# One 128x8 power for the norms of two groups in the last stage of a graph network kernel

### What does this kernel compute?

```python
edge_inputs = jnp.concatenate([node_features[src], node_features[dst], edge_features], axis=1)
h = edge_inputs @ W1 + b1
h = (h - mu) * jax.lax.rsqrt(var + LN_EPS) * ln_g + ln_b      # first norm
h = jax.nn.relu(h)
messages = (h @ W2 + b2) * jax.nn.sigmoid(edge_features @ gate_w + gate_b)
agg = jax.ops.segment_sum(messages, dst, num_segments=node_features.shape[0])
r = jax.nn.sigmoid(i_r + h_r)                                 # from agg @ W_ih.T and node_features @ W_hh.T
z = jax.nn.sigmoid(i_z + h_z)
n = jnp.tanh(i_n + r * h_n)
...
x = _layernorm(x + (1.0 - z) * n + z * node_features)         # second norm
```

### Which lines change?

The two GpSimd tensor_scalars that add the small term become adds on VectorE, one right behind the moments of each norm, into the two rows of one tile `vv[0][u]`. GpSimd does one power over both rows, for the second norm of group g-2 and the first norm of group g, and one semaphore (`rs1`) tells of both. In the first two groups only the first norm's row is there, and behind the last two groups only the second norm's. The shift and the second norm read row 1 of `rstd[0][u]`; the shift waits for the joint power of group g+2.

```diff
--- before.py
+++ after.py
@@ -436,8 +436,9 @@
         s1d = signals_by_buffer("w_in*16 x_in*16 x_st*16", E)
         s2 = signals("tr xt l_mm r_mm gelu rows_mm fg_mm sq2 mv1 rs1 xb y st2 mv2 var2 rs2 ends=trs shift x", E)
         s2d = signals_by_buffer("x_in*16 x_st*16", E)
-        s3 = signals("trs tr xt xt3 h_mm st1 mv1 var1 rs1 fg y relu gcol r_mm z_mm in_mm n_mm "
-                                       "r_gate=r_tanh z_gate=z_tanh rh ni n ya yb yt tr4 st2 mv2 var2 rs2 shift x", E)
+        s3 = signals("trs tr xt xt3 h_mm st1 mv1 var1 fg y relu gcol r_mm z_mm in_mm n_mm "
+                                       "r_gate=r_tanh z_gate=z_tanh rh ni n ya yb yt tr4 st2 mv2 var2 shift x", E)
+        s3.update(signals("rs1", E + 2))
         s3d = signals_by_buffer("x_in*16 tail_in*32 attr_in*16 gs_in*16", E)
 
         tails_in = signal("xd_in0", 32)
@@ -875,10 +876,24 @@
                     in_offset=bass.IndirectOffsetOnAxis(ap=tail_idx[:, h:h + 1].bitcast(U32), axis=0),
                 ).then_inc(tails_in.sem, 16)
 
+            def s3_power(g, u, use):
+                apart(pool, *s3["var1"](g + 1))
+                if isinstance(g, int) and g < U:
+                    pool.tensor_tensor(rstd[0][u][:, 0, :], vv[0][u][:, 0, :], neg_half[:, 0:G], ALU.pow).then_inc(s3["rs1"].sem, 1)
+                else:
+                    apart(pool, *s3["var2"](g - 1))
+                    pool.tensor_tensor(rstd[0][u][:, :, :], vv[0][u][:, :, :],
+                                       neg_half[:, :].rearrange("p (a b) -> p a b", a=2), ALU.pow).then_inc(s3["rs1"].sem, 1)
+
+            def s3_last_powers(g, u, use):
+                if isinstance(g, int) and g >= EDGE_GROUPS - U:
+                    pool.wait_ge(*s3["var2"](g + 1))
+                    pool.tensor_tensor(rstd[0][u][:, 1, :], vv[0][u][:, 1, :], neg_half[:, 0:G], ALU.pow).then_inc(s3["rs1"].sem, 1)
+
             def s3_step(at):
                 at(0, gather_src(3, x3_table, s3["trs"], range(0, G - 1)))
-                at(4, rsqrt(1, s3, 2, 1.0, LN_EPS))
-                at(2, rsqrt(0, s3, 1, 1.0, LN_EPS))
+                at(2, s3_power)
+                at(4, s3_last_powers)
                 at(0, gather_src(3, x3_table, s3["trs"], range(G - 1, G)))
                 at(4, scatter(3, out, bF, s3["x"]))
 
@@ -940,7 +955,7 @@
                     last = act.activation(bD[u][:, j, :], wide[u][:, j, :], ACT.Copy, scale=ratio[u][:, j:j + 1])
                 last.then_inc(nd["x2"].sem, 1)
 
-            def x_of(n, s, m, k, target, source, stored, root_=None):
+            def x_of(n, s, m, k, target, source, stored, root_=None, row=0):
 
                 def stage(g, u, use):
                     act.wait_ge(*s["shift"](g + 1))
@@ -950,7 +965,7 @@
                         reuse_dma(act, stored, u, use)
                     for j in range(G):
                         last = act.activation(target[u][:, j, :], source[u][:, j, :], ACT.Identity, bias=shifts[u][:, j:j + 1],
-                                              scale=(root_[u] if root_ else rstd[n][u][:, 0, :])[:, j:j + 1])
+                                              scale=(root_[u] if root_ else rstd[n][u][:, row, :])[:, j:j + 1])
                     last.then_inc(s["x"].sem, 1)
                 return stage
 
@@ -1094,7 +1109,7 @@
 
             def s3_step(at):
                 at(3, s3_gates)
-                at(4, x_of(1, s3, 2, 3, bF, [ps[u][3] for u in range(U)], None))
+                at(4, x_of(0, s3, 2, 3, bF, [ps[u][3] for u in range(U)], None, row=1))
                 at(3, s3_n)
                 at(3, s3_z)
                 at(2, s3_relu)
@@ -1982,6 +1997,19 @@
             dve.scalar_tensor_tensor(b2ih9[:, :, :], b9_low, third[:, 2:3], b9_sum, ALU.mult, ALU.add).then_inc(su["b9_done"].sem, 1)
 
 
+            def s3_variance(n, m, row):
+
+                def stage(g, u, use):
+                    dve.wait_ge(*s3[f"mv{m}"](g + 1))
+                    dve.tensor_scalar(vv[0][u][:, row, :], mv[n][u][:, :, 1], LN_EPS, None, ALU.add).then_inc(s3[f"var{m}"].sem, 1)
+                return stage
+
+            def s3_shift(g, u, use):
+                dve.wait_ge(*s3["rs1"](g + 3))
+                reuse(dve, s3["x"], g)
+                dve.scalar_tensor_tensor(shifts[u][:, :], mv[1][u][:, :, 0], -1.0, rstd[0][u][:, 1, :],
+                                         ALU.mult, ALU.mult).then_inc(s3["shift"].sem, 1)
+
             def s3_y(g, u, use):
                 dve.wait_ge(*s3["rs1"](g + 1))
                 dve.wait_ge(*s3["fg"](g + 1))
@@ -2015,9 +2043,11 @@
             def s3_step(at):
                 at(2, columns_of(3))
                 at(4, moments(1, bank(3), s3, 2, s3["tr4"]))
+                at(4, s3_variance(1, 2, 1))
                 at(2, moments(0, bank(2), s3, 1, s3["h_mm"]))
+                at(2, s3_variance(0, 1, 0))
                 at(2, scaled_by(rows["ln_g3"], 2, s3))
-                at(4, shift(1, s3, 2))
+                at(4, s3_shift)
                 at(3, s3_rh)
                 at(2, s3_y)
                 at(3, s3_ni)
```

### What does the profiler show before the change?

One profiled execution on the slowest core, in us unless ns is written; L12 is line 12 of the kernel. 1 busy time (PEld: TensorE's weight loads), 2 busy tenths in 40 slices (PEclk: granted clock), 3 DMA queues, 4 the chain that ended last, 5 costly groups with the idle time before them and its releaser, 6 DMA issues. The chain is left out here.

```text
span 3187.5 us, 65575 instructions
## 1 busy us (share of the span) xinstructions
PE 2599.1 (82%) x13804; PEld 1836.6 (58%) x13804; DVE 2387.4 (75%) x9726; ACT 1571.4 (49%) x3540; POOL 2440.0 (77%) x2712
## 2 busy tenths in 40 slices
PE   3999999999986777777775888867777599999996
PEld 2666666666664444444443888855555466666663
DVE  6999999999976666666664888857777477777775
ACT  3888888888873333333333222224445244444443
POOL 8888888888867777777775777758887477777775
PEclk9999999999995555555555999989999799999998
DMA  4434444444425555555553666746655333333331
GB/s 108 149 141 141 149 149 144 139 148 149 147 108 153 142 149 147 148 154 151 153 152 114 190 205 194 207 135 161 168 163 153 87 87 92 95 95 97 98 98 48
DMA packets 426228, 438.93 MB, mean 138 GB/s; under 512 B 124619, under 2 KB 282304, under 8 KB 426175
## 3 DMA queue, kind: packets, MB, share of 16 engines
q1 hardware_dynamic: 379325, 354.03, 36.3%
q0 software_dynamic: 43968, 83.05, 10.1%
q10 hardware_dynamic: 2882, 1.28, 0.2%
HBM read 237.28 MB, written 208.53 MB: 140 GB/s over the span
## 5 line engine op out<-in xcount | busy, mean ns | idle before, releaser
L807 POOL DMA_INDIRECT bA<-x_table,idx x392 | 383.3, 978 | 128.0 <-issue 108.5
L961 ACT ACTIVATE square<-ps 128x512 f32<-128x512 f32 x294 | 177.5, 604 | 410.8 <-PE ps L1246 280.4
L1754 DVE SCALAR_TENSOR_TENSOR sums<-mask,sums,ps 128x128 f32<-128x128 bf16 x980 | 309.5, 345 | 80.4 <-PE ps L1219 62.4
L764 POOL TENSOR_TENSOR rstd<-mv,neg_half 128x4 f32<-128x4 f32 x245 | 254.8, 1040 | 111.3 <-DVE mv L1602 111.3
L1245 PE MATMUL ps<-w_center,sums 128*128 128x128 f32 x392 | 154.5, 497 | 190.8 <-DVE sums L1754 190.7
L756 POOL TENSOR_TENSOR rstd<-vv,neg_half 128x4 f32<-128x4 f32 x245 | 249.6, 1019 | 20.4
L807 POOL DMA_INDIRECT bW<-x_table,idx x196 | 190.8, 973 | 91.1 <-issue 46.3
L1245 PEld LDWEIGHTS ps<-w_center,sums 128*128 128x128 f32 x392 | 97.3, 308 | 281.9 <-issue 236.9
L839 POOL DMA_INDIRECT x_table<-bW,scat x196 | 202.7, 1034 | 74.3 <-issue 58.8
L1602 DVE TENSOR_REDUCE mv<-square 128x4 f32<-128x516 f32 (+1 forms) x294 | 198.2, 674 | 81.4 <-ACT square L961 81.4
L839 POOL DMA_INDIRECT out<-bF,scat x196 | 194.6, 993 | 81.8 <-issue 70.0
(11 more groups left out here) (317 smaller groups left out, 7940.6 us busy)
## 6 DMA issues: line engine op xcount, KB each, us to landing
x_table<-bF SPq DMA_DIRECT2D x196, 256.0 KB, 2.0
x_table<-bW SPq DMA_DIRECT2D x98, 264.0 KB, 2.4
bA<-in_x SPq DMA_DIRECT2D x98, 256.0 KB
x_table<-bD SPq DMA_DIRECT2D x98, 256.0 KB, 2.7
out<-bO SPq DMA_DIRECT2D x98, 256.0 KB
mask<-goes_on_line SPq DMA_DIRECT2D x196, 128.0 KB
bS<-same_run SPq DMA_DIRECT2D x98, 256.0 KB
bC<-x_table SPq DMA_DIRECT2D x98, 256.0 KB
```

What stands on the lines that cost most here:

```text
L764: pool.tensor_tensor(rstd[n][u][:, 0, :], values(n, u), neg_half[:, 0:G], ALU.pow).then_inc(s[f"rs{m}"].sem, 1)
L807: pool.indirect_dma_start(out=buf[u][:, j, :], out_offset=None, in_=table_, in_offset=bass.IndirectOffsetOnAxis(ap=idx[u][:, col + j:col + ...
L961: act.activation(target[u][:, :, 0:D], ps[u][source][:, :, :], ACT.Square, scale=scale).then_inc(done.sem, 1)
L1754: dve.scalar_tensor_tensor(sums[h][u][:, j, :], mask[u][:, j, :], before, ps[u][b][:, j, :], ALU.mult, ALU.add).then_inc(s["sums"].sem, 1)
```

### What were the times without the change?

| | |
|---|---|
| median of 3 runs | 3187.17 us |
| the profiled execution | 3189.27 us, span 3187.5 us |
| TensorE, share of the span | 82% |
| VectorE | 75% |
| ScalarE | 49% |
| GpSimd | 77% |
| granted TensorE clock, mean | 0.866 |
| last stage, 2700 to 3150 us: busy | TensorE 416.66, VectorE 328.04, ScalarE 191.70, GpSimd 345.40 us of 450 |
| granted TensorE clock there | 1.00 |

### What was predicted before the run?

The prediction took a closed ring of waits in the last stage, not one full engine, to bound the kernel. A delay of 0.8 us in 49 steps added 39 us, for 3226 us, range 3192 to 3250 us.

### Did it help?

The edit cost 1.3% of the run time.

The changed kernel took 3229.2 us (median of 4 runs, 3226.9 to 3230.54) against 3187.63 us before (4 runs, 3186.9 to 3188.88). The ratio is 1.0129, with a 95% interval of 1.0112 to 1.0147: slower by 1.3%.

What follows compares the result with a forecast made beforehand.

Steps and rivals of the forecast that it cites:

- its sum: Last stage: the product of gate r starts 0.8 us later in each of 49 steps, 39 us, giving 3226 us.
- Its mechanism: Last stage: the shift waits for the joint power, so the gate r product behind it on VectorE starts about 0.8 us later.
- the ring: Last stage: VectorE's product waits for TensorE in 34 groups (21.5 us), TensorE for ScalarE in 32 of 34 (31.6 us).
- GpSimd is busy too, but nothing in the ring waits for it.: Last stage before: the shift starts at 2805.72, the second power at 2805.79, the gate r product at 2806.49.
- The rival outcome: Last stage: GpSimd's own order sets the step; 0.76 us gained in each of 49 groups, 37 us, 3150 us; chance 0.12.
- The GpSimd time that is saved becomes waiting.: GpSimd, last stage: dropping two 0.19 us tensor_scalars and joining two 1.01 us powers into one of 1.64 us only adds waiting.
- 49 x 0.8 = 39 us.: Last stage: the gate r product's delay of about 0.8 us lies in the ring and returns in every step, 39 us.

### Why was the prediction right, and where its sum was not?

The prediction was 3226 us, 3192 to 3250 us, with 0.80 for slower; 3229.2 us was measured. Its mechanism held. That its sum came out within about 3 us is luck: two errors in it nearly cancel.

**The main cause.** One power for two groups ties the older group's shift to the younger group's variance. VectorE works through its instructions in the order of the program, and behind the shift stands the 128x512 product of the gate r (`s3_rh` in the diff), one link of a closed ring: this product, the first norm's scaling and the sum for the tanh on VectorE, ScalarE's tanh, gate and relu, TensorE's sums over runs of edges. From there the ring of the kernel before went through TensorE's next products to the next product of the gate r; in the changed kernel a longer way sets the step, through VectorE's carry of the sums, moments and adds, GpSimd's joint power and the shift. Each usual step went from 13.28 to about 14.03 us. With the join alone (adds left on GpSimd) the kernel took 3233.7 us, the whole loss; with the adds alone moved to VectorE (two powers kept) 3188.41 us, no loss. With the joint power kept and only the shift put behind the product it took 3206.4 us: 22.8 us came back. The rest there is a second link that waits for the same power, the first norm's scaling, at about 0.23 us in a step, and some of the clock's falls.

**"GpSimd is busy too, but nothing in the ring waits for it."** Right. The profile of the kernel before seems to speak against it: GpSimd went from one DMA issue to the next with gaps of 0.3 us. But its results had slack: in the step that was looked at, the older group's shift was done 0.6 us before the product started. The rival outcome, that GpSimd's order sets the step and 37 us are gained, fell with the run in which the two adds moved from GpSimd to VectorE and the two powers stayed: GpSimd then waited 44.8 us of 450 for ScalarE's rows where it had waited 2.3 us, and the time stayed at 3188.41 us. The Trainium skill, "Trainium Architecture — The Big Picture", section "What this means for kernel authors", says that a matmul on TensorE does not block a copy on VectorE unless a semaphore is put between them. The trace agrees for GpSimd and VectorE: the shift hung on a semaphore before too, but one that was told in time; it now hangs on one that is told only behind the joint power, and VectorE waits at it for 33.6 us in 32 steps where it had not waited.

**"The GpSimd time that is saved becomes waiting."** Right. GpSimd's busy time from 2700 to 3150 us fell by 43.4 us, in part because about two groups fewer lie in the stretch, and it now waits there 33.6 us for VectorE's adds and 50.1 us for ScalarE's rows; before, its waits for VectorE's moments and ScalarE's rows were 5.9 and 2.3 us.

**"49 x 0.8 = 39 us."** The prediction laid the product 0.8 us later in each of 49 steps. Here the sum failed twice.

- The size per step was close, 0.75 us, but only 41 of the 48 steps between the products have it; in the run with eight transposes added in each step to fill TensorE's wait, which held the granted clock at 1.00, the first three and the last four are within 0.4 us of what they were before. There this term measured 31.4 us, both by the medians (3219.05 less 3187.64) and by the stage (666.0 less 634.6). The sum also let the product start together with the shift; in the trace it starts 0.11 us behind it.
- A term was missing. The longer ring makes TensorE wait up to 1.9 us in a step for ScalarE's relu instead of 1.1 us, and after some of these waits the granted clock fell to 0.50 for about 3.4 us. Nine steps took about 15.1 us for it, and the last 14.32 us and not 11.69. Filling the wait with those transposes took 10.2 us off the median and 12.9 us off the stage, although it is work that nothing needs. So by the medians the loss of 41.6 us is about 31 us of the ring and 10 us of the clock.

The Trainium skill, "TensorE: Matmul & The Clock Gate", Part 1, tells of two states of the gate, an idle one at half rate and a busy one at full rate, set by how busy the engine has been. The trace agrees on the two levels: around one fall the stretches read 1.00 and 0.50, and 0.81 and 0.79 only where a stretch holds a change. That the falls come with TensorE's idle time is shown by the run with the wait filled. Why one wait is followed by a fall and another is not, no run here settles: in the changed kernel some waits of 1.9 us were and some were not, with the shift put behind the product three falls came although no wait in the middle of the stage was longer than 1.5 us, and the kernel before had a wait of 2.71 us in its last step without one.

### What carries over to other kernels?

Before two small operations are joined to save an engine's time, look at when each input is ready and what stands behind each result in the consumer's order: the joint operation starts with the last input, and its earliest reader now waits for that. Busy time saved on an engine that the ring did not wait for was worth nothing here; ask first which wait ends last in each step. When TensorE's wait in a step grows, count also what its clock may cost.

### What was not expected of the hardware?

On GpSimd the 128x8 power costs 1.64 to 1.67 us and the 128x4 power 1.01 us, so a join saves 0.35 to 0.38 us of GpSimd and not nearly one operation; the rows of the kernel before showed this already. And work that no result needs can make a kernel faster: eight more transposes in a step, inside TensorE's wait, kept the granted clock at 1.00 and took 3229.2 us to 3219.05 us.
